# The last row's back stage in two halves of 125 tokens, and the ends of the engines' orders laid anew

**Trace summary.** One profiled execution on the slowest core, in us unless ns is written; L12 is line 12 of the kernel. 1 busy time (PEld: TensorE's weight loads), 2 busy tenths in 40 slices (PEclk: granted clock), 3 DMA queues, 4 the chain that ended last, 5 costly groups with the idle time before them and its releaser, 6 DMA issues.

```text
span 183.4 us, 4879 instructions; the slowest of 8 cores (182.2 to 183.5 us)
## 1 busy us (share of the span) xinstructions
PE 168.6 (92%) x1510; PEld 129.3 (70%) x1510; DVE 133.5 (73%) x641; ACT 119.7 (65%) x258; POOL 86.4 (47%) x236
## 2 busy tenths in 40 slices
PE   7979899969999999999999999999999999999871
PEld 3437666738767786897688868878778769766451
DVE  7591898596377759979886889689597699554741
ACT  2127688528588969775989659588788686753120
POOL 5133999947711585495309813951144124330400
PEclk9999999995899999999999999999999999999999
DMA  5985335799839579463551754456331000001002
GB/s 83 232 218 129 84 89 129 209 206 140 223 107 189 109 182 177 107 165 86 140 133 39 181 130 109 123 133 166 87 83 43 4 4 22 23 11 35 21 20 53
DMA packets 16051, 20.28 MB, mean 111 GB/s; under 512 B 3615, under 2 KB 15703, under 8 KB 16023
## 3 DMA queue, kind: packets, MB, share of 16 engines
q1 hardware_dynamic: 15459, 19.51, 45.0%
q10 hardware_dynamic: 564, 0.43, 1.3%
HBM read 12.24 MB, written 7.68 MB: 109 GB/s over the span
## 4 chain that ended last, share of the span: by engine, by line
PE 53%; ACT 13%; DVE 12%; issue 10%; POOL 9%; POOLq 0%; ACTq 0%; DVEq 0%
PE logits_ps L785 6%; PE back_ps L858 6%; ACT queries L1080 5%; PE front_ps L719 4%; PE back_ps L907 4%; PE logits_ps L787 4%; PE score_ps L739 4%; PE back_ps L896 3%; DVE masked L1444 3%; POOL left L1200 3%; PE score_ps L934 2%; PE mix_ps L816 2%; ACT probs L1091 2%; PE logits_ps L789 2%; DVE x L1495 2%
## 5 line engine op out<-in xcount | busy, mean ns | idle before, releaser
L1444 DVE CUSTOM_DVE_ANT_0 masked<-score_ps,later 125x125 bf16<-125x125 f32 x192 | 58.0, 350 | 12.7 <-PE score_ps L742 11.9
L1091 ACT ACTIVATE probs<-logits_ps 125x375 f32<-125x375 f32 x96 | 42.3, 487 | 7.0 <-PE logits_ps L789 6.6
L785 PE MATMUL logits_ps<-later_keys_t,ident_b 125*125 125x250 bf16 x96 | 28.4, 296 | 2.0 <-ACT probs L1091 1.3
L1080 ACT COPY queries<-logits_ps 12x1000 bf16<-12x1000 bf16 x24 | 23.6, 985 | 10.0 <-PE logits_ps L765 8.2
L787 PE MATMUL logits_ps<-queries,keys 108*125 108x250 bf16 x96 | 26.6, 277 | 0.0
L739 PE MATMUL score_ps<-keys,queries 96*125 96x250 bf16 x96 | 24.7, 283 | 0.6 <-DVE peak L1444 0.4
L1200 POOL TENSOR_TENSOR left<-whole,parts 128x250 f32<-128x250 f32 x24 | 16.1, 672 | 16.6 <-ACT parts L1066 16.6
L785 PEld LDWEIGHTS logits_ps<-later_keys_t,ident_b 125*125 125x125 bf16 x96 | 13.3, 138 | 11.3 <-ACT queries L1080 6.3
L789 PE MATMUL logits_ps<-queries,keys 108*125 108x125 bf16 x96 | 21.2, 221 | 0.0
L742 PE MATMUL score_ps<-keys,queries 96*125 96x125 bf16 x96 | 20.3, 223 | 0.0
L1224 POOL CAST shift_parts<-peak 125x8 bf16<-125x8 f32 x24 | 4.9, 204 | 28.8 <-DVE peak L1453 22.5
(11 more groups left out here) (164 smaller groups left out, 369.8 us busy)
## 6 DMA issues: line engine op xcount, KB each, us to landing
parts_kept<-parts SPq DMA_DIRECT2D x32, 187.5 KB, 3.4
queries<-parts_kept SPq DMA_DIRECT2D x48, 93.8 KB, 2.4
keys<-parts_kept SPq DMA_DIRECT2D x24, 125.0 KB, 2.7
keys<-parts_kept SPq DMA_DIRECT2D x24, 62.5 KB, 2.4
out<-result SPq DMA_DIRECT2D x7, 168.0 KB
w_i<-in_w_t SPq DMA_DIRECT2D x2, 576.0 KB, 7.0
frames<-in_frames SPq DMA_DIRECT2D x8, 93.8 KB, 4.8
wqk<-in_wqk ACTq DMA_DIRECT2D x1, 288.0 KB, 5.0
```

The costliest lines, as they stand in the source:

```text
L785: mm(bank[:, 0:NT], ident_b[0:TB, 0:TB], later_keys_t[:], start=True, stop=False, skip_group_check=True)
L1080: nc.scalar.copy(queries[r % 2][rows, g * GROUP:(g + 1) * GROUP, :].rearrange("p h (b n) -> p h b n", n=TB), turned[:, :, 0:TB].unsqueeze( ...
L1091: nc.scalar.activation(probs[G % 2][:, j, :], logits_ps[0:TB, m % 2, 0:TRI], ACT.Exp, scale=HD ** -0.5).then_inc(exp_done, 1)
L1444: last = v.tensor_tensor_reduce(masked[n % 2][:, keys_of], score_ps[0:TB, n % 2, keys_of], later[:, TB - b * TB:2 * TB], 1.0, MASKED, ALU. ...
```

**Timings so far.**

| | before |
|---|---|
| median of 3 runs | 185.78 us (185.31 to 186.48) |
| the profiled execution's own time | 185.29 us |
| its span, slowest core (core 4) | 183.5 us; the other cores 182.2 to 183.4 |
| TensorE matmul busy | 168.6 us (92%), 1510 instructions |
| VectorE busy | 133.5 us (73%), 641 instructions |
| ScalarE busy | 119.7 us (65%), 258 instructions |
| GpSimd busy | 86.4 us (47%), 236 instructions |
| chain that ended last | PE 53%, ACT 13%, DVE 12%, issue 10%, POOL 9% |

**Task.**

```python
power = fft.real ** 2 + fft.imag ** 2
log_energies = jnp.log(power @ mel_filters.T + 1e-06)
h = (log_energies @ dct.T) @ w_proj + b_proj              # (64, 250, 192)

x = layernorm(h)
q, k, v = heads(x @ wq.T + bq), heads(x @ wk.T + bk), heads(x @ wv.T + bv)
weights = softmax(where(causal, q @ k.T / 4, min))
h = h + merge(weights @ v) @ wo.T

x = layernorm(h)
codes = clip(round(x / 0.02), -128, 127)
acc1 = codes @ W1.T + b1                                  # (.., 768)
g_in = clip(round(acc1 * 0.004) - 10, -128, 127)
h = h + ((gelu_lut[g_in + 128] + 120) @ W2.T) * 1e-4 + b2
```

**Change tried.** In row 7 the steps of the back stage are taken block by block: turn (`last_turn`), copy (`last_mixed_keep`), projection (`attn_out`, into two different accumulators), residual (`last_attn_keep`), statistics (`last_stats_back`), root (`last_root`), codes (`last_codes_of`), their turn and copy (`last_codes_turn`, `last_codes_keep`), hidden layer (`last_hidden_part`, one part for the three chunks that VectorE compares and one for the three that ScalarE takes the sign of), `last_steps`, `last_signs`, then `ffn2` and `last_result`. The accumulators of row 7 are placed anew. Rows 0 to 6 are computed as before. The tables are laid anew: front and middle stages are moved by a few places from the middle of the kernel on, and at the ends the entries for row 7 are taken out of the common tables and stand in tables of their own. There are 15 fillers in `FILL_AT` where there were 29, 6 in place of 20 from place 392 on. The diff below leaves out the tables of the other stages, the new semaphores and the calls in the engines' loops.

```diff
...
-PE_BACK = (96, 102, 141, 146, 195, 201, 239, 245, 291, 296, 325, 331, 360, 365, 389, 390)
-PE_TURN2 = (106, 155, 210, 256, 301, 337, 370, 392)
-PE_OUT = (123, 124, 162, 163, 216, 217, 260, 261, 303, 304, 342, 343, 374, 375, 394, 395)
-PE_CODES = (139, 184, 232, 277, 329, 369, 388, 399)
-PE_FFN1 = (144, 157, 169, 204, 209, 214, 248, 259, 262, 282, 294, 300, 335, 349, 354, 373, 377, 381,
-    391, 393, 396, 400, 401, 402)
-PE_FFN2 = (172, 173, 221, 222, 268, 269, 309, 312, 362, 364, 385, 386, 397, 398, 403, 404)
-PE_END = 405
...
+PE_BACK = (96, 102, 141, 146, 202, 207, 239, 248, 291, 296, 326, 331, 360, 364, 389, 391)
+PE_TURN2 = (106, 155, 212, 256, 301, 336, 370)
+PE_OUT = (123, 124, 162, 163, 216, 217, 260, 261, 303, 304, 339, 340, 374, 375, 394, 397)
+PE_CODES = (139, 184, 233, 277, 324, 369, 388)
+PE_FFN1 = (144, 157, 169, 195, 203, 208, 246, 259, 262, 282, 294, 300, 328, 347, 352, 373, 377, 381,
+    390, 393, 396)
+PE_FFN2 = (172, 173, 221, 222, 268, 269, 309, 312, 361, 363, 385, 386, 398, 399, 406, 407)
+PE_LAST_TURN = (392, 395)
+PE_LAST_CODES = (400, 403)
+PE_LAST_FFN1 = (401, 402, 404, 405)
+PE_END = 408
 FILL_FIRST = 8
-FILL_AT = (1, 1, 4, 4, 40, 42, 42, 43, 43, 392, 397, 397, 397, 397, 397, 399, 399, 399, 399, 399, 399,
-    399, 399, 400, 400, 403, 403, 403, 403)
+FILL_AT = (1, 1, 4, 4, 40, 42, 42, 43, 43, 398, 401, 401, 404, 407, 407)
...
-ACT_MIXED = (74, 95, 121, 145, 169, 189, 207, 220)
-ACT_SIGNS1 = (96, 120, 147, 166, 196, 211, 221, 223)
-ACT_SIGNS2 = (98, 123, 148, 170, 200, 215, 222, 224)
-ACT_END = 225
...
+ACT_MIXED = (74, 95, 122, 145, 169, 188, 207)
+ACT_SIGNS1 = (96, 118, 147, 166, 195, 211, 221)
+ACT_SIGNS2 = (98, 121, 148, 170, 200, 215, 223)
+ACT_LAST_MIXED = (220, 222)
+ACT_LAST_SIGNS = (224, 225)
+ACT_END = 226
...
-DVE_DIVIDE = (59, 62, 82, 85, 112, 115, 136, 139, 165, 168, 183, 187, 203, 206, 217, 218)
-DVE_ATTN = (72, 94, 125, 147, 172, 193, 211, 220)
-DVE_STATS2 = (73, 96, 126, 149, 173, 194, 212, 222)
-DVE_CODES = (77, 100, 129, 153, 177, 197, 214, 224)
-DVE_CODES_T = (80, 107, 132, 157, 185, 208, 216, 225)
-DVE_STEPS = (86, 117, 142, 162, 190, 210, 219, 226)
-DVE_STEP = (97, 122, 148, 170, 198, 213, 221, 227)
-DVE_RESULT = (101, 127, 154, 179, 205, 215, 223, 228)
-DVE_END = 230
...
+DVE_DIVIDE = (59, 62, 82, 85, 115, 119, 138, 141, 165, 168, 183, 187, 202, 205, 217, 219)
+DVE_ATTN = (72, 94, 125, 147, 172, 192, 211)
+DVE_STATS2 = (73, 96, 126, 149, 173, 193, 212)
+DVE_CODES = (77, 100, 130, 153, 177, 196, 214)
+DVE_CODES_T = (80, 107, 132, 157, 182, 207, 216)
+DVE_STEPS = (86, 113, 143, 162, 190, 210, 218)
+DVE_STEP = (97, 120, 148, 170, 198, 213, 222)
+DVE_RESULT = (101, 127, 154, 179, 204, 215, 226)
+DVE_LAST_ATTN = (220, 223)
+DVE_LAST_STATS = (221, 224)
+DVE_LAST_CODES = (225, 228)
+DVE_LAST_CODES_T = (227, 230)
+DVE_LAST_STEPS = (229, 231)
+DVE_LAST_RESULT = (232, 233)
+DVE_END = 234
...
-POOL_ROOT2 = (62, 76, 91, 104, 109, 114, 118, 120)
-POOL_BASE = (63, 77, 92, 106, 111, 116, 119, 121)
-POOL_END = 122
+POOL_ROOT2 = (62, 76, 91, 104, 109, 114, 118)
+POOL_BASE = (63, 77, 92, 106, 111, 116, 119)
+POOL_LAST_ROOT = (120, 121)
+POOL_LAST_BASE = (122, 123)
+POOL_END = 124
...
         STORES = 2 * (ROWS + 1)
-        hidden = [(score_ps, 0, 0), (score_ps, 0, NT), (score_ps, 1, 0), (score_ps, 1, NT),
-                  (logits_ps, 0, 0), (logits_ps, 1, 0)]
-        def hidden_at(r, j):
-            tile, bank, col = hidden[j] if r == LAST else (back_ps, 1, (j % 2) * NT)
-            return tile[:, bank, col:col + NT]
-        def codes_wide(r):
-            return (front_ps[0:DC, :] if r == LAST else back_ps[0:DC, 1, :]).bitcast(BF16)
+        def hidden_at(j):
+            return back_ps[:, 1, (j % 2) * NT:(j % 2 + 1) * NT]
+        codes_wide = back_ps[0:DC, 1, :].bitcast(BF16)
+        def last_codes_wide(b):
+            return (front_ps if b else mix_ps)[0:DC, :].bitcast(BF16)
+        def last_attn(b):
+            return (logits_ps if b else back_ps)[0:TB, 0, 0:D]
+        def last_hidden(b, on_act):
+            if b:
+                return logits_ps[:, 0 if on_act else 1, :]
+            return score_ps[:, 1 if on_act else 0, :]
+        DVE_CHUNKS = tuple(j for j in range(FC) if j not in ACT_CHUNKS)
         def heads_turned(r, b):
@@ -852,10 +889,17 @@
                 if r == 0:
                     pe.wait_ge(bias_row_ready, 1)
                     pe.wait_ge(bias_padded, 2)
-                pe.wait_ge(mixed_t_ready, r + 1)
+                if r == LAST:
+                    pe.wait_ge(last_mixed, b + 1)
+                    if b:
+                        pe.wait_ge(exp_done, ROWS * HEADS)
+                    else:
+                        pe.wait_ge(hid1_ready, LAST)
+                else:
+                    pe.wait_ge(mixed_t_ready, r + 1)
                 for c in range(2):
                     rows = slice(0, DC + 1 - c)
-                    last = mm(back_ps[0:TB, 0, b * D:(b + 1) * D],
+                    last = mm(last_attn(b) if r == LAST else back_ps[0:TB, 0, b * D:(b + 1) * D],
                               mixed_t[rows, c, b * TB:(b + 1) * TB], wo[rows, c, :],
                               start=(c == 0), stop=(c == 1))
                 last.then_inc(attn_done, 1)
@@ -864,16 +908,13 @@
             def codes_turn(r):
-                if r == LAST:
-                    more_steps.append(load_more_steps(pe))
                 pe.wait_ge(codes_ready, r + 1)
-                if r and r != LAST:
+                if r:
                     pe.wait_ge(result_ready, r)
-                wide = codes_wide(r)
                 for c in range(2):
                     for b in range(BLOCKS):
                         o = (c * BLOCKS + b) * (TB + 1)
-                        last = nc.tensor.transpose(wide[:, o:o + TB],
+                        last = nc.tensor.transpose(codes_wide[:, o:o + TB],
                                                    codes_in[:, b, c * DC:(c + 1) * DC],
                                                    ident_b[0:TB, 0:TB])
                 last.then_inc(codes_turned, 1)
@@ -882,10 +923,6 @@
                 if pair == 0:
                     pe.wait_ge(codes_t_ready, r + 1)
-                    if r == LAST:
-                        pe.wait_ge(max_ready, ROWS * HEADS)
-                elif r == LAST:
-                    pe.wait_ge(exp_done, ROWS * HEADS)
                 elif pair == 1:
                     pe.wait_ge(above_dve, 2 * r + 1)
                 else:
@@ -893,34 +930,77 @@
                 for o in range(2):
                     j = 2 * pair + o
                     for c in range(2):
-                        last = mm(hidden_at(r, j), w1[:, c, j * 128:(j + 1) * 128], codes_t[:, c, r, :],
+                        last = mm(hidden_at(j), w1[:, c, j * 128:(j + 1) * 128], codes_t[:, c, r, :],
                                   start=(c == 0), stop=(c == 1))
                 last.then_inc(ffn1_done, 1)
             def ffn2(r, b):
-                pe.wait_ge(above_dve, 2 * r + 2)
-                pe.wait_ge(above_act, 2 * r + 2)
                 if r == LAST:
-                    pe.wait_ge(hid1_ready if b else result_ready, ROWS - 1 + b)
+                    pe.wait_ge(last_above_dve, b + 1)
+                    pe.wait_ge(last_above_act, b + 1)
+                    if b:
+                        pe.wait_ge(last_hid1, 1)
+                    else:
+                        pe.wait_ge(result_ready, LAST)
+                else:
+                    pe.wait_ge(above_dve, 2 * r + 2)
+                    pe.wait_ge(above_act, 2 * r + 2)
                 for j in range(FC):
                     last = mm(back_ps[0:TB, 1 - b if r == LAST else 1, b * D:(b + 1) * D],
                               above[:, j, b * TB:(b + 1) * TB], w2[:, j, :],
                               start=(j == 0), stop=(j == FC - 1))
                 last.then_inc(ffn2_done, 1)
-            issued = {"setup": 0, "scores": 0, "codes": 0}
+            def last_turn(b):
+                pe.wait_ge(mixed_ready, BLOCKS * LAST + b + 1)
+                pe.wait_ge(max_ready, ROWS * HEADS)
+                for c in range(2):
+                    last = nc.tensor.transpose(score_ps[0:DC, b, c * TB:(c + 1) * TB],
+                                               mixed[:, b, c * DC:(c + 1) * DC],
+                                               ident[0:TB, 0:TB])
+                last.then_inc(last_turned, 1)
+            def last_codes_turn(b):
+                if b == 0:
+                    more_steps.append(load_more_steps(pe))
+                pe.wait_ge(last_codes, b + 1)
+                for c in range(2):
+                    last = nc.tensor.transpose(last_codes_wide(b)[:, c * (TB + 1):c * (TB + 1) + TB],
+                                               codes_in[:, b, c * DC:(c + 1) * DC],
+                                               ident_b[0:TB, 0:TB])
+                last.then_inc(last_codes_turned, 1)
+            def last_hidden_part(b, on_act):
```

(193 more changed lines are left out.)

20 lines of the change are left out of this document (9 added, 11 removed), and 26 rows, old and new, of tables (ACT_EXP, DVE_MAXIMA, PE_LOGITS, PE_SCORES).

**Effect.** Change in run time: -1.2%.

| | before | after |
|---|---|---|
| median | 186.13 us (185.31 to 186.60, 4 runs) | 183.99 us (183.78 to 187.29, 4 runs) |
| ratio | | 0.988, 95% interval 0.9846 to 0.9914 |
| profiled execution, its own time | 185.29 us | 183.78 us |
| its longest span | 183.5 us (core 4) | 180.8 us (cores 2 and 5) |
| from the start of the last copy of mixed heads to the end of the last result, each of 8 cores | 15.79 to 15.81 us | 12.91 to 12.93 us |

The run of 187.29 us was one with a slowed die; the ratio leaves it out. The kernel became 1.2% faster, by 2.14 us in the medians.

The account below looks back on a forecast made before the run. TensorE was taken as busiest, but the end as bound by a serial chain over row 7. Hidden halves 3.8 plus fillers 0.3, less fixed costs 1.8 and row 6's steps 0.2, gave 2.1 us: 183.7 us, between 182.4 and 185.6.

Parts of the forecast that it names:

- the end is a serial chain over one row, with only its last step in halves: After TensorE's last attention work, row 7's steps wait on each other, 14.8 us to 179.95 us; only the result is halved.
- half of each step would hide behind the other block, 3.8 us: Row 7's back stage: halves hidden from turn and copy 0.6, projection 0.8, scaling 0.6, hidden layer about 0.8, second layer 0.6.
- 14 fewer fillers would give 0.3 us: End of TensorE's order: 14 fewer filling matmuls, of which 0.3 us was put on the chain.
- the scaling of 1.27 us would halve: Row 7's scaling, 1.27 us on the chain, was to hide 0.6 us behind the other block.
- fewer fillers are a gain in their own right: At the end of TensorE's order, 14 fewer filling matmuls were counted as 0.3 us gained on the chain.
- halved operations cost 1.8 us and row 6's steps 0.2 us: Some 8 more operations keep about 0.22 us each; ScalarE's signs in series and row 6's steps between blocks add 0.2 us.
- the orders ahead of the end are worth zero: Changed orders before the end move places by a few only; counted as zero, uncertain by half a microsecond.
- the time follows the chain one to one: Unstated: the net 2.1 us from the end's chain was taken whole off the kernel's time, with no term outside it.
- the total is 2.1 us: Whole kernel: 3.8 us hidden plus 0.3 us fillers, less 1.8 us and 0.2 us of costs, net 2.1 us.
- The way to the other side: TensorE idles more, its clock falls to 0.50, some 4 us on the chain double; about 187.7 us, chance one in ten.

**Why the prediction was right, and where its terms were not.**

The prediction was 183.7 us, 2.1 us less than before; measured were 183.99 and 2.14 us less. The main cause is the one it named: the last row's back stage is in the main a serial chain, and block 0 runs ahead of block 1 through it. With the split alone, all orders ahead of it as they were, the kernel took 183.91 us where before took 186.10. With the blocks halved but kept in step, at full clock, the stretch from the last copy of mixed heads to the last result took 17.3 us; running ahead it takes 12.9, undivided it took 15.8. (That time is called the stretch below.)

Point by point:

- That the end is a serial chain over one row, with only its last step in halves: this step was wrong in part. The scaling was one instruction for each block before the change too. And behind the projection the chain ran over row 6: its last comparison, its signs, its second layer and its result, which ended 8.74 us into the stretch, while row 7's root had been ready since 8.26. After the change row 6's comparison stands between the two blocks' residuals, its result ends at 7.58 us and the root of block 1 at 7.42. The sum had no term for that 1.16 us.
- That half of each step would hide behind the other block, 3.8 us, and that 14 fewer fillers would give 0.3 us: measured together 4.4 us at full clock (17.3 less 12.9). The sum was near, its parts were not. Turn, copy and projection were to give 1.4 us and gave none by the end of the projection (5.14 us before, 5.17 after), since row 6's pair of comparisons went in ahead of block 1's mixed heads and took 0.58 us. From there to the rounded codes 1.4 us were gained, where scaling and rounding were counted with 0.8. The codes' turn, copy and hidden layer gave 1.2 us where it had 1.3 with the comparisons and the fillers; comparisons, second layer and results gave the last 0.3 us, where the second layer alone was to give 0.6.
- That the scaling of 1.27 us would halve: it stands on the chain with 0.69 us. But it was never 1.27 us of work: without GpSimd's addition over it two scalings took 0.67 us. The step took a contended duration for a size. In a run with eight small writes added behind that addition, the two took 1.62 us.
- That fewer fillers are a gain in their own right: this step failed. The hidden layer did start 0.43 us sooner after its codes (0.48 us before, 0.05 after), but in the undivided kernel the same 6 fillers let the granted clock fall to 0.50 in the hidden layer and made the kernel 0.5% slower. It is the second block's work that makes most of the fillers dispensable.
- That halved operations cost 1.8 us and row 6's steps 0.2 us: halves without running ahead cost 1.5 us (17.3 less 15.8), row 6's places included. Most of that isn't the fixed part of VectorE's operations that the prediction counted: 0.6 us is the wait for GpSimd's second root, and 0.6 us row 6's pair of comparisons ahead of block 1's mixed heads. By these differences the gain was 0.3 us larger and the cost 0.5 us smaller than in the sum, so the stretch shrank by 2.88 us, not by 2.1. How the 2.88 us divide in the changed kernel itself was not measured.
- That the orders ahead of the end are worth zero: right, ratio 0.9987 (0.9959 to 1.0016) with them alone.
- That the time follows the chain one to one: this step was silent and wrong. The longest span shrank by about 3.1 us, 2.88 us of it the stretch; but the time stands 2.5 to 3.0 us above the longest span where it stood 1.8 us above it. So about 1.1 us came back where no row shows it. It isn't the 14 new semaphores (14 unused ones left 1.8 us; the split without them kept 3.1 to 3.5) and not the length of the programs (32 instructions more on two engines each, 8 on two others, left 1.8 us). The cause stays open.
- That the total is 2.1 us: it came true by luck as much as by the mechanism. The chain's gain was put 0.8 us too low, and the 1.1 us outside the spans, for which the sum had no term, took away about as much.
- The way to the other side, that fewer fillers let the clock fall to 0.50: it happened wherever the second block's work was taken out of the gaps (undivided with 6 fillers; in step with 6 fillers, 191.15 us), and in part without any fillers (ratio 0.992). In the changed kernel itself the clock stayed full through the last stage. The Trainium skill, "TensorE: Matmul & The Clock Gate", section "What's actually happening", says that the clock is granted by how busy the array has been recently; the stretches before each fall agree, with TensorE at work 0.42 and 0.29 of 2 us.

**What to carry to other kernels.**

A serial tail with nothing behind it is worth splitting into two independent parts when they can be offset by one stage; here the stretch went from 15.8 to 12.9 us with the offset and to 17.3 without it. Look in the chain for steps of earlier work that stand between those of the tail, as row 6's comparison did: splitting makes places for them. Before halving a duration in a sum, look in the timeline whether another engine's instruction lay over it. The 20 fillers that held the clock here could be cut to 6 only where the second block's work took their place, and a gain in the span has to be looked for again in the time of the execution.

**What the runs showed of the hardware that was not expected.**

- The time of an execution above its longest span is steady for some programs (1.75 to 1.97 us in over 90 runs of the undivided kernels) but was 2.2 to 3.5 us for those with the split, whose programs begin with the same instructions and end with the same stores. Neither 14 semaphores nor programs longer by 80 instructions moved it.
- VectorE's scaling of two tiles of 125x192 took 0.67 us alone, 1.34 us with GpSimd's addition over it, and 1.62 us when eight writes of one column each (0.33 us) followed that addition.
- The front stage has a stretch at half clock on every core, and its length has steps. The changed kernel, cores 5 and 4:

```profile
36.00:56.00 20.00, 17.96 (x127) 13.76 (x126) 13.20 (x81) 11.49 (x23) 10.61 (x31) 0.74 0.86 160
```

```profile
36.00:56.00 20.00, 16.86 (x145) 12.40 (x142) 14.66 (x88) 12.70 (x25) 10.08 (x29) 0.83 0.94 179
```

Core 5 stood at 0.74 between 36 and 56 us, core 4 at 0.83; five cores of the profiled execution were as the first and three as the second, and the five reached the last copy of mixed heads 1.1 us later on average (164.02 against 162.96 us). With the old orders ahead of the end none of the 40 cores in five profiled executions stood at 0.74, with the new ones 17 of 48 in six did. This may be what keeps the new orders from being a gain; it wasn't tried.
